# One product of a recommendation kernel's dense layer: float32 operands replaced by stacked halves in fp32r

## The chip, the cores and the metric

The kernel runs on one core of one Trainium2 chip. The metric is the device time of one execution in microseconds (us), lower is better; the median of three executions stands for a kernel.

## The reference

For a batch of 1,024 examples, 40 table lookups give an embedding `e` of 40 fields by 16. Three layers of field interactions follow, and then a small dense network:

```python
x = e
for k in (k0, k1, k2):                                # each layer has 128 outputs
    x = einsum('bhd,bmd,ohm->bod', x, e, k)
    outputs.append(sum(x, axis=-1))                   # z1, z2, z3: [1024, 128] each
h = concatenate([z1, z2, z3, dense_ctx], axis=1)      # 384 + 16 columns
h = maximum(h @ W_top1 + b_top1, 0)                   # 400 -> 512
h = maximum(h @ W_top2 + b_top2, 0)                   # 512 -> 256
y = h @ W_top3                                        # 256 -> 1
```

The change concerns one part of `h @ W_top1` alone: the 16 columns of `dense_ctx` times the last 16 rows of `W_top1`.

## The kernel before

The batch is cut into 8 tiles of 128 examples, a tile into 4 groups of 32, a group into 4 chunks of 8 examples (128 pairs of example and embedding column). The first and the last tile are written out; the six between run in a loop. The five engines run programs of their own and meet at semaphores. The order of work on each engine is written by hand: a group has 40 steps, every step of TensorE fills one bank `Y` of 512 columns, and other work is hung between steps by tables (`BLOCK_AT`, `Z3_AT`, `DENSE_AT`).

- TensorE makes the second layer: for each chunk ten banks `Y`, each by three products of 512 columns in fp32r (`xH*k1H`, `xH*k1L`, `xL*k1H`, lines 713 to 715), where H is a value rounded to fp32r and L what is left of it. The first layer (line 621), the third (645, its sum `z3`), the helper product `G` (633) and the whole dense network are float32 products. A float32 product of the program stands in the trace as two matmul instructions, an fp32r product as one.
- ScalarE scales half of the banks (line 555), GpSimd adds these (352, 356) and also issues the table lookups (323); VectorE folds the other half into the sum (439) and makes the first layer's products (403).
- The dense network is made in `dense_output(n)`. The batch is cut into five pieces of columns: three of 256 and two of 128. Each piece has seven outputs: k = 0 to 3 are the four blocks of 128 of the first dense layer, 4 and 5 the second layer, 6 the last. The first four pieces (`n < BESIDE`) are worked in the last tile, between the banks, at the steps of `DENSE_AT`; the fifth piece comes after the last bank, and for it `dense_begin` issues the products that don't need `z2` and `z3` before the last `G` and `z3`.
- An output with k < 4 is the sum of four products in one bank: with `z1` (line 684), with `wide` (685), with `z2` (686) and `z3` (687). In the fifth piece the first two are lines 661 and 662.
- `wide` [128, 1536] holds `dense` (columns 0 to 1023) and `w1d` (columns 1024 to 1535). Only its rows 0 to 15 hold values; VectorE clears the rest at the start (line 390), and TensorE multiplies over all 128 rows.

```python
pe.matmul(ps, w1[:, 0, o], z1[:, b], start=True, stop=False)
pe.matmul(ps, w1d[:, o], dense[:, b], start=False, stop=False)
```

`G` is a large working tile. Before the first `copy_G` its room serves for inputs: `k1raw` (columns 0 to 5119) and `w0b` (5120 to 6015). At the start SyncE issues the loads of these, and then waits for the lookups of the first group (`store_rows`). The loads of `w1d` and `dense` stand later on SyncE, among the weights that only the tail of the kernel needs.

Of the kernel before, what the change touches and what calls it, by code (L numbers as in the profile page):

```python
# [46 lines left out]

LINE = 512
BESIDE = OUTPUTS * (len(PIECES) - 1)

# [19 lines left out]
def build(nc, ids, offs, table, ident_in, mask_in, k0a_in, k0b_in, k1_in, k2_in, w1_in, w1d_in,  # L70
# [4 lines left out]
    with ctx:  # L75
        def sb(name, shape, dt=f32, align=32):
            return ctx.enter_context(nc.sbuf_tensor(name, shape, dt, align_bytes=align))

        def sem(name):
            return ctx.enter_context(nc.semaphore(name))  # L80
# [21 lines left out]

        wide = sb("wide", [128, B + 512])
        dense, w1d = wide[:, 0:B], wide[:, B:B + 512]
# [19 lines left out]
        k1raw = Gflat[:, 0:M * H]  # L124
        w0b = Gflat[0:PR, M * H:M * H + BLOCKS * H]

        def bank(name):
# [18 lines left out]
        e_in = [sem("e_in0"), sem("e_in1")]  # L146
        wide_clear = sem("wide_clear")
        rep_in = [sem("rep_in0"), sem("rep_in1")]
        shift_in = [sem(f"shift_in{j}") for j in range(BLOCKS)]
# [65 lines left out]
        def _(sp):  # L215
# [5 lines left out]
            sp.dma_start(mask[:, :], mask_in).then_inc(consts_in, 16)  # L221
            sp.dma_start(k1raw, k1_in).then_inc(k1_loaded, 16)

            def store_rows(T, g):
# [83 lines left out]
            sp.dma_start(w1[:, :, :], w1_in).then_inc(tail_in, 16)  # L308
            sp.wait_ge(wide_clear, 1)
            sp.dma_start(w1d[0:D, :], w1d_in).then_inc(tail_in, 16)  # L310
            sp.dma_start(w2[:, :, :], w2_in).then_inc(tail_in, 16)
            sp.dma_start(dense[0:D, :], dense_in).then_inc(tail_in, 16)
            all_tiles(sp, tile)

            sp.wait_ge(tail_in, 128)
            sp.wait_ge(mlp_act, OUTPUTS * len(PIECES))
# [72 lines left out]
        def _(dve):  # L389
            dve.memset(wide[:, :], 0.0).then_inc(wide_clear, 1)  # L390
            dve.wait_ge(w0_in, 32)
# [82 lines left out]
            x_low(0, 0)  # L474
            sum_z1(0, 0)
            product(0, 1, 0)
            all_tiles(dve, tile)
# [6 lines left out]
        def _(act):  # L484
            act.preload_act_table(ACT.Relu)
            act.wait_ge(k1_loaded, 16)
            act.activation(k1H[:, :], k1raw, ACT.Copy).then_inc(k1_high, 1)

            def copy_eT(T, g):
# [36 lines left out]
            def activate(n):  # L526
                piece, k = divmod(n, OUTPUTS)
                lo, hi = PIECES[piece]
                w = hi - lo
                ps = pP[:, 0:w] if n < BESIDE else tail_bank(n)  # L530
                if n == 0:
                    act.wait_ge(tail_in, 128)
                act.wait_ge(mlp_ps, n + 1)
                if k < 4:
                    a = act.activation(h1[:, k, 0:w], ps, ACT.Relu, bias=b1[:, k:k + 1])
                elif k < 6:
                    a = act.activation(h2[:, k - 4, 0:w], ps, ACT.Relu, bias=b2[:, k - 4:k - 3])
                else:
                    a = act.activation(y[:, lo:hi], ps[0:1, :], ACT.Copy)
                a.then_inc(mlp_act, 1)  # L540
# [57 lines left out]
        def _(pe):  # L598
# [38 lines left out]
            def z3_part(T, m, bank):  # L637
                if m == 0:
                    pe.wait_ge(g_copied, TILE_CHUNKS * (T + 1))
                    pe.wait_ge(tail_in, 128)  # L640
                    if due(T):
                        pe.wait_ge(z3_ready, T)
                    if is_tile(T, TILES - 2):
                        pe.wait_ge(mlp_act, DENSE_FIRST)
# [19 lines left out]
            def dense_output(n):  # L664
# [4 lines left out]
                if n == 0:  # L669
                    pe.wait_ge(tail_in, 128)  # L670
                    pe.wait_ge(z3_ready, TILES - 2)
# [184 lines left out]
```

## Time and profile before

| what | value |
|---|---|
| device time, median of 3 (lowest, highest) | 1352.41 us (1351.15, 1352.86) |
| device time of the profiled execution | 1353.23 us |
| its span | 1351.1 us |
| TensorE matmul, busy | 1299.8 us (96%) |
| TensorE weight loads, busy | 980.8 us (73%) |
| VectorE, busy | 1110.5 us (82%) |
| ScalarE, busy | 812.7 us (60%) |
| GpSimd, busy | 1030.2 us (76%) |
| mean granted clock of TensorE | 0.991 of full speed |

A share of busy time is a mean over the whole span. Matmuls overlap in the trace (a matmul's length holds its way through the array), so the time that one costs is read from the distance between the starts of neighbours, not from its length.

### The profile page before, as it was taken

How to read it: one execution, taken by the hardware profiler on the slowest of the kernel's cores; microseconds unless marked ns; L12 is line 12 of the kernel's file. 1: busy time of each engine (PE TensorE's matmuls, PEld its weight loads, DVE VectorE, ACT ScalarE, POOL GpSimd, SP SyncE). 2: the span in 40 equal slices, each digit the busy share in tenths (PEclk: the TensorE clock that was granted, in tenths of full speed). 3: DMA queues.
4: the chain of work that ended last, by engine and by line, in shares of the span. 5: the costliest groups of instructions: out<-in, count | busy, mean ns of one | idle time of the engine just before them, and what ended most of it. 6: DMA issues, size and time to landing. Idle time of an engine off the chain costs nothing.

```text
span 1351.1 us, 26009 instructions
## 1 busy us (share of the span) xinstructions
PE 1299.8 (96%) x5556; PEld 980.8 (73%) x5556; DVE 1110.5 (82%) x2979; ACT 812.7 (60%) x2805; POOL 1030.2 (76%) x870
## 2 busy tenths in 40 slices
PE   1689999999999999999999999999999999999998
PEld 1457777777777777777777777777777777777786
DVE  3379999888898988888899888888998888776663
ACT  1356666666666666666666666666666665655562
POOL 7598888888888888888888878888888887643341
PEclk9799999999999999999999999999999999999998
DMA  5532222222222222221222222222222222120000
GB/s 171 196 73 68 70 70 64 55 68 59 48 65 67 69 61 58 67 62 41 65 68 69 58 58 69 59 44 64 70 70 53 62 62 54 49 59 10 3 1 1
DMA packets 136319, 83.73 MB, mean 62 GB/s; under 512 B 94191, under 2 KB 104687, under 8 KB 135936
## 3 DMA queue, kind: packets, MB, share of 16 engines
q1 hardware_dynamic: 125952, 79.89, 21.1%
q0 software_dynamic: 10240, 2.64, 2.4%
q14 instruction: 108, 0.88, 0.2%
q8 instruction: 19, 0.31, 0.1%
HBM read 75.91 MB, written 3.94 MB: 59 GB/s over the span
## 4 chain that ended last, share of the span: by engine, by line
PE 85%; POOL 7%; issue 4%; ACT 2%; DVE 1%; DMA 1%; SPq 0%; ACTq 0%; POOLq 0%; DVEq 0%
PE Y L713 20%; PE Y L715 19%; PE Y L714 19%; PE pX L621 13%; PE pG L633 5%; PE pP L645 5%; POOL rows L323 3%; POOL acc L356 3%; ACT scaled L555 1%; PE pP L691 1%; PE pG L645 1%; DVE acc L439 1%; POOL acc L352 1%; PE pP L686 0%; PE pP L687 0%
## 5 line engine op out<-in xcount | busy, mean ns | idle before, releaser
L555 ACT ACTIVATE scaled<-Y,eT 128x128 f32<-128x128 f32 x2560 | 731.6, 371 | 481.1 <-PE Y L715 477.6
L439 DVE SCALAR_TENSOR_TENSOR acc<-Y,eT,acc 128x128 f32<-128x128 f32 x2560 | 711.8, 342 | 168.1 <-PE Y L715 117.8
L713 PE MATMUL Y<-k1H,xH 128*128 128x512 f32 x1280 | 635.0, 496 | 10.8 <-DVE acc L439 8.6
L356 POOL TENSOR_TENSOR acc<-acc,scaled 128x512 f32<-128x512 f32 x384 | 506.8, 1320 | 71.1 <-ACT scaled L555 52.6
L715 PE MATMUL Y<-k1H,xL 128*128 128x512 f32 x1280 | 504.7, 394 | 0.0
L714 PE MATMUL Y<-k1L,xH 128*128 128x512 f32 x1280 | 503.0, 393 | 0.0
L323 POOL DMA_INDIRECT rows<-in_table,idx x300 | 302.3, 1008 | 48.6 <-issue 24.7
L713 PEld LDWEIGHTS Y<-k1H,xH 128*128 128x128 f32 x1280 | 242.3, 189 | 110.2 <-issue 47.7
L714 PEld LDWEIGHTS Y<-k1L,xH 128*128 128x128 f32 x1280 | 243.3, 190 | 85.2 <-issue 50.6
L352 POOL TENSOR_TENSOR acc<-scaled 128x512 f32<-128x512 f32 x128 | 178.6, 1395 | 163.9 <-ACT scaled L555 163.0
L715 PEld LDWEIGHTS Y<-k1H,xL 128*128 128x128 f32 x1280 | 241.0, 188 | 55.6
L403 DVE TENSOR_TENSOR prod<-prod,eRep 120x512 f32<-120x512 f32 x224 | 251.1, 1121 | 16.0 <-DMA prod<-e 16.0
L621 PE MATMUL pX<-prod,w 120*128 120x512 f32 x448 | 232.7, 602 | 7.1 <-DVE prod L403 6.9
L423 DVE TENSOR_REDUCE x<-acc 128x128 f32<-128x512 f32 x128 | 137.5, 1075 | 15.6 <-issue 10.7
L645 PEld LDWEIGHTS pP<-G,k 128*128 128x128 f32 x560 | 105.4, 188 | 28.8
L621 PEld LDWEIGHTS pX<-prod,w 120*128 120x128 f32 x448 | 83.7, 192 | 33.0 <-DVE prod L403 14.2
L645 PE MATMUL pP<-G,k 128*128 (+1 forms) x560 | 107.1, 272 | 0.0
L633 PE MATMUL pG<-eBlk,x 128*128 128x328 f32 x256 | 92.1, 441 | 2.3 <-DVE x L423 2.2
L511 ACT ACTIVATE G<-pG 128x328 f32 (+1 forms) x128 | 59.1, 462 | 8.8 <-PE pG L633 8.8
L633 PEld LDWEIGHTS pG<-eBlk,x 128*128 128x128 f32 x256 | 48.1, 189 | 13.3 <-DVE x L423 2.9
L774 PE MATMUL pP<-ident 128*128 128x128 f32 x16 | 3.8, 429 | 27.0 <-DMA eRep<-e 27.0
L323 POOL DMA_INDIRECT rows<-in_table,idx_all x20 | 24.9, 1247 | 6.1 <-issue 5.8
(70 smaller groups left out, 292.0 us busy)
## 6 DMA issues: line engine op xcount, KB each, us to landing
prod<-e SPq DMA_DIRECT2D x224, 240.0 KB
eRep<-e SPq DMA_DIRECT2D x32, 240.0 KB
rows<-in_table,idx POOLq DMA_INDIRECT x300
eBlk<-eT SPq DMA_DIRECT2D x256, 10.0 KB
e<-rows SPq DMA_DIRECT2D x192, 20.0 KB
G<-in_k SPq DMA_DIRECT2D x1, 2560.0 KB, 11.5
mixed<-e SPq DMA_DIRECT2D x64, 40.0 KB
k<-in_k SPq DMA_DIRECT2D x1, 2560.0 KB, 8.7
```

Source lines behind the costliest of these rows:

```text
L323: pool.indirect_dma_start(rows[:, half, q, :], None, table, bass.IndirectOffsetOnAxis(which, 0)).then_inc(gathered[half], 16)
L352: pool.tensor_tensor(total, scaled[:, 0, :], scaled[:, 1, :], ALU.add).then_inc(add_done, 1)
L356: pool.tensor_tensor(total, total, scaled[:, i, :], ALU.add).then_inc(add_done, 1)
L403: dve.tensor_tensor(prod[:, j, :], prod[:, j, :], eRep[:, g % 2, :], ALU.mult).then_inc(prod_ready, 1)
L439: dve.scalar_tensor_tensor(total, Y[s % RING][:, q * H:(q + 1) * H], eT[:, g % 2, c, m:m + 1], total, ALU.mult, ALU.add).then_inc(stt_done, 1)
L555: o = act.activation(scaled[:, a, q * H:(q + 1) * H], Y[s % RING][:, q * H:(q + 1) * H], ACT.Copy, scale=eT[:, g % 2, c, m:m + 1])
L621: pe.matmul(pX1[:, :], w0[:, j, :], prod[:, j, :], start=j == 0, stop=j == BLOCKS - 1).then_inc(prod_used, 1)
L633: pe.matmul(pG[:, 0:GCOLS], x2[:, t % 2, :], eBlk[:, g % 2, c, :, :].rearrange("n b m -> n (b m)"), start=True, stop=True).then_inc(g_ps, 1)
L645: a = pe.matmul(bank[:, 0:TILE_B], k2[:, m, :], G[:, bass.ds(T % 2, 1), m, :].rearrange("h one b -> h (one b)"), start=m == 0, stop=m == M ...
L713: pe.matmul(y_, xH[:, half, x], k1H[:, w], start=True, stop=False)
L714: pe.matmul(y_, xH[:, half, x], k1L[:, w], start=False, stop=False)
L715: return pe.matmul(y_, xL[:, half, x], k1H[:, w], start=False, stop=True)
```

## The change

`wide` becomes an fp32r tile. The values go first into `wide_raw`, a float32 region of 1,536 columns of `G` (from column 6144), three times: `dense` and `w1d` into rows 0 to 15, 32 to 47 and 64 to 79. ScalarE copies all of `wide_raw` to `wide`, which rounds it to fp32r. VectorE then replaces two parts by what the rounding left: `dense` in rows 64 to 79, and `w1d` in rows 32 to 47. So the one product over 128 rows sums high*high (rows 0 to 15), high*low (32 to 47) and low*high (64 to 79), and the remaining rows are zero. The product of lines 685 and 662 keeps its place and its shape, now with fp32r operands, and so is one matmul instruction instead of two. The diff:

```diff
--- before.py
+++ after.py
@@ -46,6 +46,7 @@
 OUTPUTS = 7
 
 LINE = 512
+WIDE_AT = 6144
 BESIDE = OUTPUTS * (len(PIECES) - 1)
 
 
@@ -100,7 +101,9 @@
         e = mixed[0:2 * M, 0:NG].rearrange("p (two i n) -> p two i n", two=2, i=CHUNKS // 2)
         y = mixed[96:97, 0:B]
 
-        wide = sb("wide", [128, B + 512])
+
+
+        wide = sb("wide", [128, B + 512], f32r)
         dense, w1d = wide[:, 0:B], wide[:, B:B + 512]
 
         eT = sb("eT", [128, 2, CHUNKS, M])
@@ -123,6 +126,7 @@
         Gflat = G[:, :, :, :].rearrange("p a m b -> p (a m b)")
         k1raw = Gflat[:, 0:M * H]
         w0b = Gflat[0:PR, M * H:M * H + BLOCKS * H]
+        wide_raw = Gflat[:, WIDE_AT:WIDE_AT + B + 512]
 
         def bank(name):
             return ctx.enter_context(nc.psum_tensor(name, [128, 512], f32))
@@ -145,6 +149,9 @@
         e_stored = sem("e_stored")
         e_in = [sem("e_in0"), sem("e_in1")]
         wide_clear = sem("wide_clear")
+        wide_in = sem("wide_in")
+        wide_high = sem("wide_high")
+        wide_ready = sem("wide_ready")
         rep_in = [sem("rep_in0"), sem("rep_in1")]
         shift_in = [sem(f"shift_in{j}") for j in range(BLOCKS)]
         prep_ps = sem("prep_ps")
@@ -220,6 +227,10 @@
             sp.dma_start(ident[:, :], ident_in).then_inc(consts_in, 16)
             sp.dma_start(mask[:, :], mask_in).then_inc(consts_in, 16)
             sp.dma_start(k1raw, k1_in).then_inc(k1_loaded, 16)
+            sp.wait_ge(wide_clear, 1)
+            for row in (0, 32, 64):
+                sp.dma_start(wide_raw[row:row + D, 0:B], dense_in).then_inc(wide_in, 16)
+                sp.dma_start(wide_raw[row:row + D, B:B + 512], w1d_in).then_inc(wide_in, 16)
 
             def store_rows(T, g):
                 T, g = group_at(T, g)
@@ -306,13 +317,10 @@
             sp.dma_start(b2[:, :], b2_in).then_inc(tail_in, 16)
             sp.dma_start(w3[:, :], w3_in).then_inc(tail_in, 16)
             sp.dma_start(w1[:, :, :], w1_in).then_inc(tail_in, 16)
-            sp.wait_ge(wide_clear, 1)
-            sp.dma_start(w1d[0:D, :], w1d_in).then_inc(tail_in, 16)
             sp.dma_start(w2[:, :, :], w2_in).then_inc(tail_in, 16)
-            sp.dma_start(dense[0:D, :], dense_in).then_inc(tail_in, 16)
             all_tiles(sp, tile)
 
-            sp.wait_ge(tail_in, 128)
+            sp.wait_ge(tail_in, 96)
             sp.wait_ge(mlp_act, OUTPUTS * len(PIECES))
             sp.dma_start(out.rearrange("b one -> one b"), y).then_inc(stored, 16)
             sp.wait_ge(stored, 16)
@@ -387,7 +395,7 @@
 
         @block.vector
         def _(dve):
-            dve.memset(wide[:, :], 0.0).then_inc(wide_clear, 1)
+            dve.memset(wide_raw, 0.0).then_inc(wide_clear, 1)
             dve.wait_ge(w0_in, 32)
             w0flat = w0[:, :, :].rearrange("p j h -> p (j h)")
             dve.tensor_tensor(w0flat, w0flat, w0b, ALU.add).then_inc(w0_ready, 1)
@@ -473,6 +481,12 @@
                 product(0, 0, j)
             x_low(0, 0)
             sum_z1(0, 0)
+            dve.wait_ge(wide_high, 1)
+            for rows_, columns in ((slice(64, 64 + D), slice(0, B)),
+                                   (slice(32, 32 + D), slice(B, B + 512))):
+                part = wide[rows_, columns]
+                dve.tensor_tensor(part, wide_raw[rows_, columns], part.bitcast(f32),
+                                  ALU.subtract).then_inc(wide_ready, 1)
             product(0, 1, 0)
             all_tiles(dve, tile)
             sum_x2(ALL_CHUNKS - 2, TILE_CHUNKS - 2)
@@ -485,6 +499,8 @@
             act.preload_act_table(ACT.Relu)
             act.wait_ge(k1_loaded, 16)
             act.activation(k1H[:, :], k1raw, ACT.Copy).then_inc(k1_high, 1)
+            act.wait_ge(wide_in, 96)
+            act.activation(wide[:, :], wide_raw, ACT.Copy).then_inc(wide_high, 1)
 
             def copy_eT(T, g):
                 T, g = group_at(T, g)
@@ -529,7 +545,7 @@
                 w = hi - lo
                 ps = pP[:, 0:w] if n < BESIDE else tail_bank(n)
                 if n == 0:
-                    act.wait_ge(tail_in, 128)
+                    act.wait_ge(tail_in, 96)
                 act.wait_ge(mlp_ps, n + 1)
                 if k < 4:
                     a = act.activation(h1[:, k, 0:w], ps, ACT.Relu, bias=b1[:, k:k + 1])
@@ -637,7 +653,7 @@
             def z3_part(T, m, bank):
                 if m == 0:
                     pe.wait_ge(g_copied, TILE_CHUNKS * (T + 1))
-                    pe.wait_ge(tail_in, 128)
+                    pe.wait_ge(tail_in, 96)
                     if due(T):
                         pe.wait_ge(z3_ready, T)
                     if is_tile(T, TILES - 2):
@@ -667,7 +683,8 @@
                 b, w = slice(lo, hi), hi - lo
                 ps = pP[:, 0:w] if n < BESIDE else tail_bank(n)
                 if n == 0:
-                    pe.wait_ge(tail_in, 128)
+                    pe.wait_ge(tail_in, 96)
+                    pe.wait_ge(wide_ready, 2)
                     pe.wait_ge(z3_ready, TILES - 2)
                 if n == DENSE_FIRST:
                     pe.wait_ge(z3_ready, TILES - 1)
```

On SyncE's queue at the start, before: the last of the early loads, and the first stores of looked-up rows (`e`). "x6" counts equal rows.

```order
L220 DMA ident<-in_ident 128x128
L221 DMA mask<-in_mask 128x8
L222 DMA G<-in_k 128x5120
L231 DMA e<-rows 32x10x16 x6
L257 DMA eRep<-e 120x1x512
```

The same place of the changed kernel:

```order
L227 DMA ident<-in_ident 128x128
L228 DMA mask<-in_mask 128x8
L229 DMA G<-in_k 128x5120
L232 DMA G<-in_dense 16x1024
L233 DMA G<-in_w1d 16x512
L232 DMA G<-in_dense 16x1024
L233 DMA G<-in_w1d 16x512
L232 DMA G<-in_dense 16x1024
L233 DMA G<-in_w1d 16x512
L242 DMA e<-rows 32x10x16 x6
L268 DMA eRep<-e 120x1x512
```

Six loads now stand between the load of `k1` and the first store; the two later ones, among the weights of the tail, are gone.

On VectorE at the start, before (`w` is `w0`, `pX` the bank of the first layer, `z` is `z1`):

```order
L390 MEMSET wide 128x1536
L393 TENSOR_TENSOR w<-w,G 120x896
L395 TENSOR_TENSOR k1L<-G,k1H 128x5120
L403 TENSOR_TENSOR prod<-prod,eRep 120x512 x7
L409 TENSOR_TENSOR xL<-pX,xH 128x512
L415 TENSOR_REDUCE z<-pX 128x32
L403 TENSOR_TENSOR prod<-prod,eRep 120x512 x3
```

And in the changed kernel:

```order
L398 MEMSET G 128x1536
L401 TENSOR_TENSOR w<-w,G 120x896
L403 TENSOR_TENSOR k1L<-G,k1H 128x5120
L411 TENSOR_TENSOR prod<-prod,eRep 120x512 x7
L417 TENSOR_TENSOR xL<-pX,xH 128x512
L423 TENSOR_REDUCE z<-pX 128x32
L488 TENSOR_TENSOR wide<-G,wide 16x1024
L488 TENSOR_TENSOR wide<-G,wide 16x512
L411 TENSOR_TENSOR prod<-prod,eRep 120x512 x3
```

Two subtractions on 16 partitions stand between the first group's sum of `z1` and the second group's first product. On ScalarE one copy of 128x1536 stands between the rounding of `k1` and the first `eT`. On TensorE no row changes its place.

## Rows read from the trace of the kernel before

**Rows 1.** the page: busy time by engine, and the chain that ended last

```profile
PE 1299.8 (96%) x5556; PEld 980.8 (73%) x5556; DVE 1110.5 (82%) x2979; ACT 812.7 (60%) x2805; POOL 1030.2 (76%) x870
...
PE 85%; POOL 7%; issue 4%; ACT 2%; DVE 1%; DMA 1%; SPq 0%; ACTq 0%; POOLq 0%; DVEq 0%
```

**Rows 2.** three stretches: busy time of each engine (instructions), clock, DMA

```profile
core 0: us, PE busy (x) PEld busy (x) DVE busy (x) ACT busy (x) POOL busy (x), PEclk, DMA share, GB/s
900.00:1060.00 160.00, 159.88 (x684) 120.32 (x683) 143.09 (x383) 102.22 (x358) 133.01 (x113) 1.00 0.24 59
1130.00:1180.00 50.00, 50.00 (x229) 39.42 (x228) 36.12 (x103) 29.09 (x102) 34.23 (x31) 1.00 0.20 48
1280.00:1325.50 45.50, 45.40 (x220) 35.95 (x219) 31.04 (x98) 28.30 (x100) 21.89 (x17) 1.00 0.00 1
```

**Rows 3.** TensorE in order of time around the first dense output: start, length

```profile
1132.39 0.39 PE L715 MATMUL Y<-k1H,xL 128*128 128x512 f32 x1
1132.62 0.59 PE L684 MATMUL pP<-z,w 128*128 128x256 f32 x2
1133.05 0.59 PE L685 MATMUL pP<-wide 128*128 128x256 f32 x2
...
1134.57 0.40 PE L714 MATMUL Y<-k1L,xH 128*128 128x512 f32 x1
```

**Rows 4.** groups of matmuls by line and shape, TensorE, whole span

```profile
L685 PE MATMUL pP<-wide 128*128 128x256 f32 x24 | 7.1, 379 | 0.0
...
L685 PE MATMUL pP<-wide 128*128 128x128 f32 x8 | 1.5, 275 | 0.0
```

**Rows 5.** TensorE in order of time, an output of 128 columns

```profile
1307.29 0.39 PE L685 MATMUL pP<-wide 128*128 128x128 f32 x2
1307.52 0.39 PE L686 MATMUL pP<-z,w 128*128 128x128 f32 x2
```

**Rows 6.** weight loads (PEld) and matmuls in order of time, 1319 us

```profile
1319.38 0.19 PEld L713 LDWEIGHTS Y<-k1H,xH 128*128 128x128 f32 x1 [0.23 <-DVE acc L439]
...
1319.48 0.19 PEld L714 LDWEIGHTS Y<-k1L,xH 128*128 128x128 f32 x1
...
1319.71 0.39 PE L714 MATMUL Y<-k1L,xH 128*128 128x512 f32 x1
```

**Rows 7.** all engines in order of time after the last bank

```profile
1329.59 1.46 PE L633 MATMUL pG<-eBlk,x 128*128 128x328 f32 x2 [2.23 <-DVE x L423]
...
1331.58 11.40 PE L645 MATMUL pG<-G,k 128*128 128x128 f32 x80 [0.53 <-ACT G L511]
```

**Rows 8.** stretches near the end: TensorE busy (instructions), granted clock, DMA

```profile
1330.00:1331.00 1.00, 1.00 (x2) 0.50 0.00 0
1336.00:1337.00 1.00, 1.00 (x10) 0.88 0.00 0
1343.00:1351.10 8.10, 4.67 (x36) 1.00 0.01 3
```

**Rows 9.** all engines in order of time, the start

```profile
3.53 0.43 SPq L222 DMA_DIRECT2D G<-in_k  x1
...
15.07 4.47 ACT L487 ACTIVATE k1H<-G 128x5120 fp32r<-128x5120 f32 x1 [13.03 <-DMA G<-in_k]
...
18.72 2.87 SPq L231 DMA_DIRECT2D e<-rows  x6
...
19.57 5.49 DVE L395 TENSOR_TENSOR k1L<-G,k1H 128x5120 fp32r<-128x5120 f32 x1 [10.58 <-ACT k1H L487]
...
28.78 1.41 DVE L403 TENSOR_TENSOR prod<-prod,eRep 120x512 f32<-120x512 f32 x2 [3.72 <-DMA prod<-e]
...
35.35 0.30 ACT L496 ACTIVATE eT<-pG 128x160 f32<-128x160 f32 x1 [15.81 <-PE pG L611]
...
46.37 0.69 DVE L403 TENSOR_TENSOR prod<-prod,eRep 120x512 f32<-120x512 f32 x1 [6.49 <-DMA prod<-e]
...
51.73 1.28 POOL L352 TENSOR_TENSOR acc<-scaled 128x512 f32<-128x512 f32 x1 [13.79 <-ACT scaled L555]
```

## The prediction, made before the changed kernel ran

> **What bounds the kernel now.** I read the page first, then the busy time by stage, then TensorE instruction by instruction at the places of the change, and last the start of the program. The page gives TensorE 96% of the span, and the chain that ended last lies on TensorE for 85% of it [rows 1]. A mean says nothing of one stage, so the table by stage decides. In the steady tiles TensorE is busy 159.88 of 160 us. In the last tile, where the dense network is worked in, it is busy 50.00 of 50 us early on and 45.40 of 45.5 us at the end, while VectorE has 36.12 of 50 and 31.04 of 45.5 us, ScalarE less [rows 2]. The reader is to see that nothing but TensorE sets the pace from 1130 to 1325 us: a TensorE microsecond saved there is one saved at the end, as long as the others keep up. In the steady tiles VectorE does 143.09 us of work in 160 (89%) and TensorE still doesn't wait; in the last tile VectorE stands at 68 to 72%.
>
> **What a product costs now.** Lengths overlap, so I take distances between starts. Around the first dense output, the `z1` pair starts at 1132.62 and the `wide` pair at 1133.05: 0.43 us for a float32 product of 256 columns. The fp32r product of 512 columns ahead of them starts at 1132.39, thus takes 0.23 us. From 1132.62 to line 714 at 1134.57 are 1.95 us, which is four float32 products (1.72) and one fp32r product (0.23): changing between the two kinds costs nothing that shows [rows 3]. With 128 columns the float32 product takes 1307.52 - 1307.29 = 0.23, to two digits; half of the 256-column one would be 0.215, and I take 0.22 [rows 5]. In the last tile there are 24 + 8 instructions of line 685, two to a product: 12 products of 256 columns and 4 of 128 [rows 4].
>
> **What it costs as fp32r.** No row shows fp32r at 256 or 128 columns, so both ends are bounded. A float32 product of 256 columns takes 0.43 us, an fp32r one of 512 takes 0.23: per column that is 1.68 ns against 0.45, a factor of 3.7, so I read four passes against one. One pass of 256 columns is then 0.43 / 4 = 0.107 us. Two of these are 0.215, and the row for 512 shows 0.23, so each fp32r product has some 0.015 us more. Estimate for 256 columns: 0.107 + 0.015 = 0.123 us. The upper end is 0.23, that of 512 columns, if something fixed (the weight load) sets it; the lower end is 0.107. The weight load can be seen: where TensorE had stood still, the fp32r load of line 713 starts at 1319.38, the next load at 1319.48, and the second matmul at 1319.71, one product after it. A load is thus done after 0.10 us, and isn't the 0.23 [rows 6]. That is why I take the lower part of the range. With 128 columns one pass is 0.054 us, so the load's 0.10 would set the pace, and I take 0.11; the upper end is 0.22, no gain.
>
> The Trainium skill, page "TensorE: Matmul & The Clock Gate", sections "Back-to-back issue gap" and "LDWEIGHTS (loading the stationary operand)", gives N / 2.4 + 2.5 ns for a product at full clock, and a weight load of P / 1.2 ns for P columns. For 512 columns that is 216 ns, where the trace has 0.23 us; for the load 107 ns, where it has 0.10. By the page's figures (109 ns and 107 ns) the saving would be an estimated 12 x 0.321 + 4 x 0.113 = 4.3 us. The trace's longer product decides.
>
> **The sum in the last tile.** 12 x (0.430 - 0.123) = 3.68 us, and 4 x (0.22 - 0.11) = 0.44 us: 4.1 us. The ends: 12 x (0.43 - 0.23) + 0 = 2.4 us, and 12 x (0.43 - 0.107) + 4 x (0.22 - 0.10) = 4.4 us.
>
> **The other four products** (line 662, 128 columns, fifth piece) also shrink by 0.44 us in all. Right behind them TensorE stands still for 2.23 us until VectorE has the last `x2` [rows 7]. VectorE's own end does not depend on them, so this 0.44 us only widens the hole: worth nothing. Without that cover it would be 0.44 us more.
>
> **The start: SyncE.** The six new loads stand behind the load of `k1`, issued at 3.53. At 0.43 us each they are issued by about 6.6 us. The next thing on that queue is the first store, which went out at 18.72 since it waits for lookups [rows 9]. The clearing of the region is long done (VectorE does it first). So issuing costs nothing, with 12 us of cover. The loads carry 3 x 96 = 288 KB, a ninth of `k1`'s 2,560 (128 x 5120 floats). Behind `k1` in the same queue they don't delay it; if they are mixed with it, `k1` comes a ninth of its 11.5 us (3.53 to 15.07) later at most, 1.3 us. What is late then: ScalarE's rounding (15.07) and VectorE's `k1L` (19.57, 5.49 us, so done at 25.06). VectorE's next work after it came at 28.78 in the trace, so 1.3 us is covered there. But GpSimd's lookups are touched, and they set the start; see the rivals. The two removed later loads stood in front of a store that waits for lookups far longer: nothing.
>
> **The start: ScalarE.** The copy is 1536 / 5120 of `k1`'s 4.47 us [rows 9]: 1.34 us, from 19.5 or from the landing of the loads, if that is later. `k1` landed at 15.07; a ninth of its 11.5 us more for the six gives 16.4. ScalarE is idle until 35.35 [rows 9], so the copy, done by 21, has 14 us of cover.
>
> **The start: VectorE.** Two subtractions of 1024 and 512 columns, at `k1L`'s rate of 5.49 us for 5120 columns, are 1.10 + 0.55 = 1.65 us. They start when `z1` is summed (39.88), and the next product waited 6.49 us for its DMA, until 46.37 [rows 9]. Behind them are queued the second group's products, for which TensorE waits; they would be late only from 6.49 us on. Cost nothing.
>
> The Trainium skill, page "SBUF — State Buffer", section "Who interferes with whom", says that a VectorE operation with both inputs in SBUF shuts out a GpSimd operation that reads SBUF. The two subtractions are of this kind. GpSimd did nothing from 37.94 to 51.73 (13.79 us idle before that add), so there is nobody to shut out [rows 9], and the sum stays as it is, by the rule or without.
>
> **How the numbers follow.** The sum is made against the profiled execution, 1353.23 us, span 1351.1 and 2.1 around it: it would go to 1349.1. That execution was 0.8 us above the median of 1352.41, so the median should go to 1348.3. About 0.2% (2.7 us) is what a measurement of this kernel can tell from no change.
>
> **The rivals.**
> 1. *The product of 256 columns doesn't get below the 512-column one.* For it: no narrower fp32r product is in the trace. Against it: the load takes 0.10. It gives 2.4 us, 1350.0: within 0.2%. Chance 0.12.
> 2. *The gain turns into waits.* With fewer TensorE cycles per step VectorE or ScalarE may become late at single steps, above all at the last chunks, where TensorE already waits here and there (45.40 of 45.5) [rows 2]. If a half is lost, 2.05 us: 1350.4. Against it VectorE's 28 to 32% of free time. Chance 0.07.
> 3. *The product is as slow as before in fp32r, or isn't reached*: 1352.4. Chance 0.03.
> 4. *Slower: the clock at the end.* After the hole of 2.23 us the granted clock falls to 0.50 (1.2 GHz), and it is back within the microsecond from 1336, three quarters of which ran at full clock [rows 7, 8]. The hole now becomes 2.67 us, and it comes 4.1 us earlier. The product `z3` that follows is 11.40 us long, until 1342.98, and TensorE is then busy 4.67 us more [rows 7, 8]. Should the clock stay down to the end, the 6.7 us from 1336.2 to 1342.98 and these 4.67 would take twice as long: 11.4 - 4.1 = +7.3 us, 1359.7. It decides from 6.8 us lost (4.1 + 2.7), which is just when the clock comes back only behind `z3`. Against it, it came back in the midst of this same dense stretch. Chance 0.05. The other way, with no fall at all, half of the 6.6 us at 0.50 is won: 1345.0, chance 0.03.
> 5. *The start shifts.* While VectorE makes `k1L`, one lookup of GpSimd takes 5.76 us [rows 9]. If `k1` lands up to 1.3 us later, another lookup is hit; one lookup's length (0.95 us) is what can be lost or won: 1347.3 to 1349.3. It changes the size, not the sign.
>
> **Chances and range.** My forecast, 3.4 us or more, has 0.70. With the no-fall case (0.03) and 0.02 of rival 2, where little is lost, faster by over 0.2% has 0.75. Rivals 1 to 3 without that part, within 0.2%: 0.20. Rival 4, slower: 0.05. The range goes up to rival 1 and rival 2 with 0.8 us for the start, 1351.2, and down to the largest sum and a lookup, 1346.6.
>
> **What the profile would show.** TensorE's distance from the `wide` product to the next at 0.12 us in place of 0.43, in 12 places, with one instruction to a product; TensorE still 50.0 of 50 us busy in the last tile; the last `G` product some 4 us earlier against the first bank; ScalarE's copy done before 22 us and VectorE's first product of the second group still at 46.4 us. The prediction is wrong if the distance is 0.2 or more, if holes open on TensorE between 1130 and 1320 us, or if the second group's products start later.

## The result, and the profile after

The changed kernel takes 1346.18 us (median of 6, 1345.00 to 1347.09) against 1352.86 us of the kernel before (median of 6, 1351.15 to 1355.36). The ratio is 0.9953, with a 95% interval of 0.9941 to 0.9965: 6.4 us less, between 4.7 and 8.0. The prediction said 4.1 us less and a range from 1346.6 us; the direction was right, and the time is 0.4 us below the range.

The page of the changed kernel, to be read beside [rows 1]: TensorE stays at 96% and holds 86% of the chain.

```profile
PE 1291.3 (96%) x5536; PEld 977.0 (73%) x5536; DVE 1112.2 (83%) x2981; ACT 811.9 (60%) x2806; POOL 1028.0 (76%) x870
...
PE 86%; POOL 6%; issue 4%; DVE 2%; DMA 1%; ACT 1%; SPq 0%; DVEq 0%; POOLq 0%; ACTq 0%
```

Line numbers move by 7 to 17: the banks are lines 730 to 732, the `wide` product 702 and 678, VectorE's sum of `x2` 431, ScalarE's scaling 571.

**The first dense output** of the changed kernel, TensorE in order of time (start, length), against [rows 3]:

```profile
1131.20 0.39 PE L732 MATMUL Y<-k1H,xL 128*128 128x512 f32 x1
1131.43 0.65 PE L701 MATMUL pP<-z,w 128*128 128x256 f32 x2
1131.73 0.47 PE L702 MATMUL pP<-wide 128*128 128x256 f32 x1
1132.04 0.59 PE L703 MATMUL pP<-z,w 128*128 128x256 f32 x2
...
1133.13 0.39 PE L731 MATMUL Y<-k1L,xH 128*128 128x512 f32 x1
```

The last start before the four products is 1131.20, and with 0.23 us for that bank product they begin at 1131.43. Of the twelve outputs with 256 columns this one is the odd one out (1.70 us from line 701 to 731); the other eleven take 1.64 or 1.65 us, where before all twelve took 1.95 to 1.97. That is 0.31 us less for each. The recorded starts within the four (0.24 to 0.30, 0.31, 0.43) share this out among the neighbours, so only the whole distance is to be read. 1.64 less three float32 products (1.29) and a bank product (0.23) is 0.12 us for the fp32r product. With 128 columns, against [rows 5]:

```profile
1302.08 0.31 PE L702 MATMUL pP<-wide 128*128 128x128 f32 x1
1302.22 0.44 PE L703 MATMUL pP<-z,w 128*128 128x128 f32 x2
```

Here the distance from line 701 to the second bank product is 1.01 to 1.02 us in the four outputs, before 1.12 to 1.13: 0.11 us less for each.

**By stage.** The sums of `x2`, one for each of the 128 chunks, are marks that stand in both traces in equal order. Three stages of the changed kernel, by its marks of chunks 10, 109 and 126 and the last one (columns: stretch, its length, then busy time with instructions of TensorE, its weight loads, VectorE, ScalarE, GpSimd; then granted clock, DMA share, GB/s):

```profile
169.80:1124.30 954.50, 953.15 (x4068) 719.86 (x4066) 856.40 (x2302) 612.03 (x2138) 794.54 (x670) 1.00 0.25 62
1124.30:1317.00 192.70, 192.68 (x873) 150.29 (x872) 135.47 (x387) 113.75 (x394) 101.61 (x84) 1.00 0.11 28
1323.20:1344.40 21.20, 16.15 (x118) 14.73 (x118) 1.02 (x2) 3.50 (x10) 0.00 (x0) 0.92 0.00 1
```

And the same stages before:

```profile
168.50:1125.50 957.00, 955.92 (x4068) 719.03 (x4066) 857.33 (x2302) 613.57 (x2138) 796.61 (x670) 1.00 0.24 61
1125.50:1322.20 196.70, 196.67 (x888) 153.85 (x887) 135.28 (x386) 113.99 (x394) 101.64 (x84) 1.00 0.11 27
1328.50:1351.10 22.60, 17.53 (x118) 15.69 (x118) 1.02 (x1) 3.51 (x10) 0.00 (x0) 0.85 0.00 1
```

The mark of chunk 10 stands at 168.5 before and 169.8 now. So: the start +1.3 us; chunks 10 to 109, all but the first few of them in the looped tiles, which hold nothing of the change, 957.0 to 954.5, -2.5; chunks 109 to 126, in which all sixteen worked-in dense outputs lie, 196.73 to 192.65, -4.1; the end behind the last mark, 22.6 to 21.2, -1.4. From the mark of chunk 126 to the last one both take 6.28 us. Together -6.7, the difference of the spans (1351.1 and 1344.4). The forecast knew only one of these terms.

**The looped stage.** One turn from a tile to the next before, first ScalarE's, then GpSimd's, then VectorE's rows (start, length; in brackets the idle time before), with TensorE's wait for VectorE's product:

```profile
980.90 3.21 ACT L555 ACTIVATE scaled<-Y,eT 128x128 f32<-128x128 f32 x12 [2.51 <-PE Y L715]
...
983.24 1.29 POOL L352 TENSOR_TENSOR acc<-scaled 128x512 f32<-128x512 f32 x1 [0.73 <-ACT scaled L555]
...
981.31 1.05 DVE L423 TENSOR_REDUCE x<-acc 128x128 f32<-128x512 f32 x1 [2.06 <-issue]
...
983.31 1.76 DVE L403 TENSOR_TENSOR prod<-prod,eRep 120x512 f32<-120x512 f32 x1
...
985.13 0.30 PEld L621 LDWEIGHTS pX<-prod,w 120*128 120x128 f32 x2 [0.46 <-DVE prod L403]
...
990.62 1.09 DVE L423 TENSOR_REDUCE x<-acc 128x128 f32<-128x512 f32 x1
```

The same turn after:

```profile
979.55 3.20 ACT L571 ACTIVATE scaled<-Y,eT 128x128 f32<-128x128 f32 x12 [1.63 <-issue]
...
982.04 1.29 POOL L360 TENSOR_TENSOR acc<-scaled 128x512 f32<-128x512 f32 x1
...
980.82 1.07 DVE L431 TENSOR_REDUCE x<-acc 128x128 f32<-128x512 f32 x1 [2.04 <-issue]
...
982.84 1.05 DVE L411 TENSOR_TENSOR prod<-prod,eRep 120x512 f32<-120x512 f32 x1
...
989.44 1.08 DVE L431 TENSOR_REDUCE x<-acc 128x128 f32<-128x512 f32 x1
```

All engines turn. VectorE loses 2.04 to 2.06 us before its sum of `x2` in both. But ScalarE comes back 0.41 us ahead of that sum before (980.90 against 981.31), and 1.27 us ahead of it after. Before, its stall is 2.51 us, put down to TensorE; but the bank that it takes next, found by counting the banks from the start, was full at 978.42, when the stall had hardly begun. After, it is 1.63 us, put down to nothing ("issue"). GpSimd's add follows ScalarE: at 983.24 before, at the same time as VectorE's `prod` at 983.31, which then takes 1.76 us; after, it begins at 982.04, is nearly past when `prod` starts at 982.84, and `prod` takes 1.05. TensorE needs that `prod`: before, its first-layer product waited 0.46 us for it; after, it did not wait. The next sum comes 9.31 us after the first before, and 8.62 now. Over the five turns written so in the trace the distance was 9.30, 7.95, 9.12, 9.32 and 9.31 us before, and 8.50 to 8.62 after, and to the sum after that 16.95 to 17.66 before and 16.94 to 16.98 after: in four of five turns about 0.5 to 0.7 us is won.

The other turn, the one with 7.95 us, shows what the loss hangs on. ScalarE's stall is the longest there (2.72 us), yet nothing is lost, because the add comes just behind `prod`:

```profile
518.84 0.68 DVE L403 TENSOR_TENSOR prod<-prod,eRep 120x512 f32<-120x512 f32 x1
518.90 1.78 POOL L352 TENSOR_TENSOR acc<-scaled 128x512 f32<-128x512 f32 x1 [0.94 <-ACT scaled L555]
```

So the one that starts second is the one made long. `prod` takes 0.68 us when it starts first, 1.76 when the add started 0.07 us ahead of it, 1.05 when the add is 0.80 ahead and nearly done.

The Trainium skill, page "SBUF — State Buffer", section "Who interferes with whom", states that a VectorE instruction with two inputs in SBUF contends with a GpSimd instruction that reads SBUF, and that the order of issue decides which of the two is blocked. `prod` and the add are such a pair, and the 1.76 and 0.68 us of `prod` and the 1.78 us of the add agree with it.

**The end.** TensorE behind the last bank, and then its granted clock by microsecond (columns: stretch, length, busy, clock, DMA), against [rows 7, 8]:

```profile
1324.31 0.82 PE L649 MATMUL pG<-eBlk,x 128*128 128x328 f32 x2 [2.74 <-DVE x L431]
1325.66 10.66 PE L661 MATMUL pG<-G,k 128*128 128x128 f32 x80 [0.53 <-ACT G L527]
...
1327.00:1328.00 1.00, 1.00 (x7) 0.50 0.00 0
1328.00:1329.00 1.00, 1.00 (x7) 0.63 0.00 0
1329.00:1330.00 1.00, 1.00 (x11) 1.00 0.00 0
```

The hole grew from 2.23 to 2.74 us, as the four shorter `wide` products of the last piece leave it. The clock fell to 0.50 (1.2 GHz) behind it again, but was back in the microsecond from 1328, after some 3.4 us; before, after 6.6. The stage's mean clock is 0.92 against 0.85.

**The start**, against [rows 9] (GpSimd and TensorE left out):

```profile
6.42 0.42 SPq L233 DMA_DIRECT2D G<-in_w1d  x1
...
16.27 4.47 ACT L501 ACTIVATE k1H<-G 128x5120 fp32r<-128x5120 f32 x1 [14.24 <-DMA G<-in_k]
...
20.65 1.47 ACT L503 ACTIVATE wide<-G 128x1536 fp32r<-128x1536 f32 x1
20.77 5.49 DVE L403 TENSOR_TENSOR k1L<-G,k1H 128x5120 fp32r<-128x5120 f32 x1 [12.22 <-ACT k1H L501]
...
40.63 1.93 DVE L488 TENSOR_TENSOR wide<-G,wide 16x1024 fp32r<-16x1024 f32 x2
...
47.62 0.69 DVE L411 TENSOR_TENSOR prod<-prod,eRep 120x512 f32<-120x512 f32 x1 [5.06 <-DMA prod<-e]
```

The six loads were issued by 6.84 us, the rounding of `k1` began at 16.27 in place of 15.07, the copy took 1.47 us, and the two subtractions 1.93, ahead of the second group's `prod`, which came at 47.62 in place of 46.37.

### The profile page after: what moved, and what is told of

Its sections match the earlier page's. It is cut to its first block, busy times and chain, and to the rows that moved or that the text cites. A ratio compares the mean times of both kernels' runs of the same rounds, so it can differ in the third digit from the quotient of the medians.

```text
span 1344.4 us, 25977 instructions
## 1 busy us (share of the span) xinstructions
PE 1291.3 (96%) x5536; PEld 977.0 (73%) x5536; DVE 1112.2 (83%) x2981; ACT 811.9 (60%) x2806; POOL 1028.0 (76%) x870
## 4 chain that ended last, share of the span: by engine, by line
PE 86%; POOL 6%; issue 4%; DVE 2%; DMA 1%; ACT 1%; SPq 0%; DVEq 0%; POOLq 0%; ACTq 0%
PE Y L730 20%; PE Y L732 20%; PE Y L731 20%; PE pX L637 13%; PE pG L649 5%; PE pP L661 5%; POOL rows L331 3%; POOL acc L364 2%; DVE acc L447 1%; PE pP L708 1%; PE pG L661 1%; POOL acc L360 1%; PE pP L703 0%; ACT scaled L571 0%; PE pP L704 0%
## 5 line engine op out<-in xcount | busy, mean ns | idle before, releaser
L364 POOL TENSOR_TENSOR acc<-acc,scaled 128x512 f32<-128x512 f32 x384 | 506.6, 1319 | 68.9 <-ACT scaled L571 50.9
## 6 DMA issues: line engine op xcount, KB each, us to landing
G<-in_k SPq DMA_DIRECT2D x1, 2560.0 KB, 12.7
```

Source lines behind the costliest of these rows:

```text
L364: pool.tensor_tensor(total, total, scaled[:, i, :], ALU.add).then_inc(add_done, 1)
```

## The experiments

The question was where 2.5 us in a loop without the change came from, and whether the start and the end belong to the change. The theory: ScalarE's program has one instruction more ahead of the loop, and the place of the loop's code decides how long ScalarE stalls at each turn. The rival: the turn follows from the later start or the other engines' programs.

**One, two and eight ScalarE instructions ahead of the loop, nothing else**

```diff
             act.activation(k1H[:, :], k1raw, ACT.Copy).then_inc(k1_high, 1)
+            for i in range(1):              # 2 and 8 in the other two
+                act.activation(h2[:, 0, i:i + 1], k1raw[:, i:i + 1], ACT.Copy)
```

> The kernel before, with one extra ScalarE instruction of one column (a copy into a cell of h2 that is overwritten later) behind the rounding of k1; nothing else. Theory (the length of ScalarE's turn at the loop depends on how many instructions stand ahead of the loop): ScalarE resumes about 0.9 us earlier at each turn, as in the changed kernel (idle 1.6 us in place of 2.5), the chunks behind a turn come 0.7 us earlier at four of five turns, and the time falls by 2.4 us, to a ratio of 0.998. Rival (the turns moved for another reason: the later start, or VectorE's or SyncE's programs): turns as before, 9.3 us from the first to the second sum of x2, ratio 1.000.

> The kernel before with two such ScalarE instructions ahead of the loop. If only the position against a small step of instruction loading counts, the turn goes back to 2.5 us or takes a third value; if what counts is merely not being the old program, as with one: idle 1.6 us and ratio 0.998. Rival: 1.000 and turns as before.

> The kernel before with eight such ScalarE instructions ahead of the loop. The same question with a larger shift: a turn whose length changes step by step with the count speaks for the position of the loop's code, a turn of 2.5 us for chance. Eight short copies cost ScalarE under 2 us at a place where it is idle for 15.8 us, so nothing by themselves.

With one: 1350.96 us against 1352.34, ratio 0.9985 (0.9975 to 0.9994), so 2.0 us less, between 0.8 and 3.4. Chunks 10 to 109 take 954.6 us. The row of the turn, ScalarE:

```profile
978.43 3.34 ACT L557 ACTIVATE scaled<-Y,eT 128x128 f32<-128x128 f32 x12 [1.47 <-POOL acc L356]
```

With two: 954.4 us in the loop, the turns as with one, ratio 0.9987 (0.9974 to 1.0001). With eight the stall is in two pieces, the first as short as with one, the second after six scalings:

```profile
980.85 1.66 ACT L557 ACTIVATE scaled<-Y,eT 128x128 f32<-128x128 f32 x6 [1.77 <-issue]
982.93 1.66 ACT L557 ACTIVATE scaled<-Y,eT 128x128 f32<-128x128 f32 x6 [0.42 <-issue]
```

Its first to second sum of `x2` takes 8.93 to 9.09 us, the loop 956.3 us, and the ratio is 0.9996 (0.9984 to 1.0007). So an instruction that does no useful work takes 2.4 us from the loop, and seven more give 1.7 of them back. The theory's first prediction is met by the trace and the time; the rival's (turns as before, 1.000) is not.

**The copy moved from ScalarE to VectorE**

```diff
-            act.wait_ge(wide_in, 96)
-            act.activation(wide[:, :], wide_raw, ACT.Copy).then_inc(wide_high, 1)
...
+            dve.wait_ge(wide_in, 96)
+            dve.tensor_copy(wide[:, :], wide_raw).then_inc(wide_high, 1)
             dve.wait_ge(wide_high, 1)
```

> The changed kernel, with the copy that rounds wide moved from ScalarE to VectorE (ahead of the two subtractions, where VectorE is idle for 5 us). ScalarE's program is then that of the kernel before. Theory: the turns go back to those of before (idle 2.5 us, 9.3 us from the first to the second sum of x2), the last tile keeps its 4.1 us, so the ratio to before is about 0.9975 with the start 1.2 us late, against 0.9953 for the changed kernel. Rival (the turns moved because of the start or of the other engines' programs): the turns stay at 8.5 us, ratio 0.995.

1348.86 us, ratio 0.9972 (0.9962 to 0.9983): 3.8 us less than before, between 2.3 and 5.1. ScalarE at the turn, and the two stages:

```profile
983.23 3.21 ACT L571 ACTIVATE scaled<-Y,eT 128x128 f32<-128x128 f32 x12 [2.57 <-PE Y L732]
...
170.20:1127.80 957.60, 956.54 (x4068) 718.82 (x4066) 858.97 (x2302) 613.51 (x2138) 794.67 (x670) 1.00 0.25 61
1127.80:1320.50 192.70, 192.67 (x873) 150.26 (x872) 135.46 (x387) 114.03 (x394) 101.72 (x84) 1.00 0.11 28
```

The stall is 2.57 us again and the loop 957.6 us, while the last chunks keep their 192.7. This is the change with the turn of the kernel before, and its 3.8 us are the forecast's 4.1.

**Sixteen and 48 instructions, and eight on VectorE instead**

```diff
             act.activation(k1H[:, :], k1raw, ACT.Copy).then_inc(k1_high, 1)
+            for i in range(16):             # 48 in the other
+                act.activation(h2[:, 0, i:i + 1], k1raw[:, i:i + 1], ACT.Copy)
```

```diff
             sum_z1(0, 0)
+            for i in range(8):
+                dve.memset(h2[:, 0, i:i + 1], 0.0)
             product(0, 1, 0)
```

> The kernel before with 16 one-column ScalarE copies ahead of the loop. Read from the profile alone. Theory (the position of the loop's code decides where ScalarE stalls while it turns): the stall of the turn is again split otherwise than with 0 (2.5 us in one piece), 1 or 2 (1.65 us) and 8 (1.75 us, then 0.4 us a little later); its second piece lies still later, or is gone. Rival (any extra instruction gives the same short turn, and 8 was an outlier): 1.65 us and 8.5 us from the first to the second sum of x2.

> The kernel before with 48 such copies ahead of the loop, for the same question: by position, yet another place or size of the stall, possibly longer than 2.5 us in total; by the rival, 1.65 us and 8.5 us.

> The kernel before with 8 VectorE instructions of one column ahead of the loop, ScalarE's program untouched. VectorE also stalls at each turn (2.06 us, named issue) ahead of the first sum of x2. If position counts there as well, that 2.06 changes; the changed kernel with 2 more VectorE instructions showed 2.04. ScalarE's stall should stay at 2.5 us and the first to second sum of x2 near 9.1 to 9.3, since ScalarE's program is the old one.

One execution each: 1353.52, 1351.00 and 1350.69 us, which says little by itself; the turns say more. With 16, ScalarE stalls longest:

```profile
984.87 3.21 ACT L557 ACTIVATE scaled<-Y,eT 128x128 f32<-128x128 f32 x12 [3.73 <-PE Y L717]
...
986.07 0.50 PE L715 MATMUL Y<-k1H,xH 128*128 128x512 f32 x1 [1.29 <-ACT scaled L557]
```

It starts 0.86 us behind the first sum of `x2` (984.01), not ahead of it, and the loop takes 958.9 us. The loss has another way here: `prod` starts ahead of the add and takes 0.68 us at all five turns, but TensorE itself now waits 0.98 to 1.37 us for ScalarE to free a bank. I had expected the second piece to move on or go, and got one long piece. With 48 the turn is the short one again (1.50 to 1.74 us, loop 954.3), where I had looked for another place or size: one count more of this kind can't tell a step from a period. With eight VectorE instructions the loop takes 957.0 us and ScalarE's stall is 2.33 to 2.57, as before, and VectorE's own stays at 2.05 to 2.23. So it is ScalarE's program that counts, and not just any change.

**The product in float32 with all the preparation kept**

```diff
-                pe.matmul(ps, w1d[:, o], dense[:, b], start=False, stop=False)
+                pe.matmul(ps, w1d[:, o].bitcast(f32), dense[:, b].bitcast(f32), start=False,
+                                  stop=False)
```

> The changed kernel with all its preparation (six loads, ScalarE's copy, two subtractions), but the product itself read as float32 again (two matmul instructions). Theory: the last 17 chunks take 196.7 us again, as before; the turns keep the short form, 954.5 us from chunk 10 to 109; the preparation costs 0 to 0.9 us at the start. So 4.1 us slower than the changed kernel, and 2.4 us less whatever the start costs faster than before: ratio 0.998 to 0.999. Rival (the fp32r product is worth more than its 4.1 us, and the rest of the 6.4 is its doing too): ratio 1.000 and 957 us in the loop.

Both places of the product are changed so. 1350.99 us against 1353.00, ratio 0.9981 (0.9972 to 0.9991): 2.6 us less, between 1.2 and 3.8. The three stages:

```profile
169.00:1123.30 954.30, 953.06 (x4068) 720.40 (x4066) 856.68 (x2302) 611.96 (x2138) 794.42 (x670) 1.00 0.25 62
1123.30:1320.10 196.80, 196.78 (x889) 153.97 (x888) 135.31 (x387) 113.73 (x394) 101.54 (x84) 1.00 0.11 27
1326.40:1346.00 19.60, 14.69 (x118) 13.28 (x118) 0.99 (x1) 3.50 (x10) 0.00 (x0) 1.00 0.00 1
```

The loop is short (954.3), the last chunks are as before (196.8). The mark of chunk 10 stands at 169.0, within what kernels without the six loads show. Everything but the matmul's kind thus gives the 2 to 3 us of the turn, and the matmul's kind gives 4.1 of stage time.

**The changed kernel with 16 ScalarE instructions in all**

```diff
             act.activation(wide[:, :], wide_raw, ACT.Copy).then_inc(wide_high, 1)
+            for i in range(15):
+                act.activation(h2[:, 0, i:i + 1], k1raw[:, i:i + 1], ACT.Copy)
```

> The changed kernel with 15 one-column ScalarE copies more ahead of the loop, so 16 instructions more than before. Theory (position of ScalarE's loop): the turns take the long form of the kernel before with 16 copies, 958.9 us from chunk 10 to 109 in place of 954.5, while the last 17 chunks stay at 192.6: 4.4 us slower than the changed kernel, ratio to before 0.9985. The gain of the matmul is then almost hidden by something that does no work. Rival (the changed kernel's loop is short for another reason than ScalarE's position): 954.5 us, ratio 0.995.

1352.01 us, ratio 0.9995 (0.9985 to 1.0004).

```profile
169.40:1128.40 959.00, 952.80 (x4068) 720.89 (x4066) 856.62 (x2301) 611.96 (x2138) 793.61 (x670) 1.00 0.25 61
1128.40:1321.10 192.70, 192.68 (x873) 150.40 (x872) 135.69 (x387) 113.86 (x394) 101.63 (x84) 1.00 0.11 28
```

959.0 us in the loop and 192.7 behind it, both as expected: the whole gain of the matmul is there, and the time, no longer to be told from that of before, doesn't show it. The ratio was expected at 0.9985, which is the edge of the interval; by the two stages it should be 2.1 us less (-4.1 and +2.0), measured were 0.7 (-0.5 to 2.0).

**The six loads issued later**

```diff
-            sp.wait_ge(wide_clear, 1)       # behind the load of k1
-            for row in (0, 32, 64):
-                ...
             load_shifts(0, 0, 2, BLOCKS)
+            sp.wait_ge(wide_clear, 1)
+            for row in (0, 32, 64):
+                ...
...
             x_high(0, 0)
+            act.wait_ge(wide_in, 96)
+            act.activation(wide[:, :], wide_raw, ACT.Copy).then_inc(wide_high, 1)
             all_tiles(act, tile)
```

> The changed kernel with its six early loads issued behind the first group's loads (before SyncE waits for the second group's lookups, from about 30.5 us), and ScalarE's copy behind the first xH. Still one more ScalarE instruction ahead of the loop. Theory (the loads mixed into k1's transfer hold k1 back by 1.2 us): the rounding of k1 starts near 15 us again in place of 16.2, and the first chunks come up to 0.8 us earlier; the loop's turns stay at 8.5 us, the last tile at 192.6 us: ratio 0.995 to 0.9945 to before. Rival (the start is set by lookups and the clock, not by k1): k1 earlier, but the chunks where they were, ratio as the changed kernel, 0.995. A third way: the late loads collide with the stores of the second group and make the start later, ratio 0.996.

1348.69 us, ratio 0.9980 (0.9970 to 0.9990): worse than the changed kernel's 0.9953. The start (ScalarE, SyncE's queue, VectorE):

```profile
14.60 4.47 ACT L501 ACTIVATE k1H<-G 128x5120 fp32r<-128x5120 f32 x1 [12.56 <-DMA G<-in_k]
...
32.79 0.42 SPq L308 DMA_DIRECT2D G<-in_w1d  x1
...
37.69 0.69 DVE L411 TENSOR_TENSOR prod<-prod,eRep 120x512 f32<-120x512 f32 x1 [1.00 <-DMA prod<-e]
...
39.57 2.85 SPq L238 DMA_DIRECT2D e<-rows  x6
40.46 0.60 ACT L520 ACTIVATE xH<-pX 128x512 fp32r<-128x512 f32 x1 [5.37 <-PE pX L637]
```

`k1` is early again (14.60), as expected, but that wins nothing: the last `prod` of the first group and its `xH` slip (37.69 and 40.46, against 36.77 and 38.68 in the changed kernel), the stores of the second group go out at 39.57 in place of 37.28, its `prod` at 50.74, and chunk 10 at 172.1. The third way of the expectation came true, larger than I had it. The loop (954.4) and the last chunks (192.6) are as in the changed kernel.

**All marks together** (us; start is the mark of chunk 10, end what lies behind the last mark, clock the mean granted clock in it):

```
kernel               start   10-109  109-126  end   clock at the end
before               168.5   957.0   196.7    22.6  0.85
before_act1          168.8   954.6   196.8    19.7  1.00
before_act2          169.9   954.4   196.7    22.6  0.85
before_act8          169.6   956.3   196.8    21.1  0.92
before_act16         169.7   958.9   196.7    19.8  1.00
before_act48         168.8   954.3   196.7    22.7  0.84
before_dve8          166.2   957.0   196.7    22.7  0.84
changed kernel       169.8   954.5   192.6    21.2  0.92
after_copy_on_dve    170.2   957.6   192.6    21.2  0.92
after_product_f32    169.0   954.3   196.8    19.6  1.00
after_act16          169.4   959.0   192.7    22.6  0.85
after_late_loads     172.1   954.4   192.6    19.6  1.00
```

The two stages in the middle hardly vary within their kind, and the two outer ones vary by themselves. The end takes 19.6 to 22.7 us with equal code, by where the clock falls and returns: the 1.4 us between the two first profiles are no property of the change. The start takes 166.2 to 169.9 us without the six loads and 169.0 to 170.2 with them: 1.3 us between the two first profiles can't be told from this spread, and a cost of up to about a microsecond stays open.

## Why the prediction was wrong

- *TensorE sets the pace in the last tile, so a microsecond saved there is one at the end*: right. The matmuls became 12 x 0.31 + 4 x 0.11 = 4.2 us shorter, and the stage 4.1 us. No gain turned into waits (rival 2).
- *An fp32r product of 256 columns takes 0.123 us, one of 128 columns 0.11*: right, 0.12 and 0.11. Rival 1, the fixed 0.23, is out. The load seen in [rows 6] was the row that decided it.
- *The four products of the fifth piece are worth nothing*: right. They went from 0.22 us to 0.11, and the hole behind them from 2.23 to 2.74 us.
- *The start costs nothing*: the bound of 1.3 us on `k1`'s delay was met nearly in full (1.2 us), so the loads are mixed with `k1`'s transfer and don't stand behind it. ScalarE's and VectorE's additions were covered as said, the copy by 22.1 us, the subtractions by 42.6. That the start as a whole is free isn't shown; in the two profiles the second group's first product was 1.25 us later, which the prediction had named as a sign against it, and the spread of equal code is larger.
- *The clock at the end* (rival 4): kernels with equal tail code show it falling for long, for short or not at all (0.84 to 1.00 in the table); neither of the rival's cases is the change's doing. But the spread that it makes, 3 us between profiles of equal code, belonged in the range for a median of a few executions, and I took 1351.1 us of a single trace as the kernel's.
- *The start shifts* (rival 5): no second lookup was hit. The one beside `k1L` took 6.19 us in place of 5.76, and the last lookup of the group ended at 34.62 in place of 35.19. The 5.76 us, which the prediction gives to [rows 9], isn't among these rows; it is the lookup at 20.12 in the trace of before.
- *The range*: its lower end doesn't follow from the terms named for it. 1352.41 less the largest sum (4.4) and a lookup (0.95) is 1347.1; 1346.6 takes a further 0.44 us, the products of the fifth piece, which the same text put at nothing. The measured 1346.18 lies below both.
- **The step that failed** is "the start: ScalarE", where the copy "has 14 us of cover". It was priced as work in time, and as such it cost nothing. It is also one instruction more ahead of a loop, and so moved the loop's code; that was worth -2.5 us in stage time, six tenths of the forecast. The forecast has no term for it and no rival. In the trace of before it could have been seen that ScalarE stalls 2.5 us at each turn against a bank of TensorE that had long been full; that this hangs on the count of instructions could not.
- The sum closes within the intervals: 4.1 us forecast and found, and 2.4 us (954.6 against 957.0 by one dummy instruction) give 6.5 us; measured were 6.4 (4.7 to 8.0). Taken apart by experiment: without the turn's gain 3.8 us (2.3 to 5.1), without the matmul's 2.6 (1.2 to 3.8).

What is shown is that the stall depends on how many instructions stand ahead of the loop in ScalarE's program. What makes the stall itself is only in part to be seen: the queue that loads instructions carried seven packets of 8 KB within 7 us at each of the five turns of the kernel before, and few otherwise. The 10 us from 976 and the 60 us from 900:

```profile
q14 instruction: 7, 0.06, 1.8%
...
q14 instruction: 5, 0.04, 0.3%
```

For which engine a packet was, the trace doesn't say, so that ScalarE waits for its own is argued and not shown. The Trainium skill, page "Runtime: NRT & Kernel Launch", section "Instruction fetch mechanics", says that a taken branch whose target is outside the window of loaded instructions forces a fetch before execution can go on. The loads at the turns, the stall's change with the number of ScalarE's instructions alone (0, 1, 2, 8, 16, 48), and its two pieces at eight agree with this; why 48 is as good as 1, the runs don't say.

No tried version beats the changed kernel: it happens to have ScalarE's loop at a good place.

## What to carry to other kernels

Look at the distances, not the lengths. In these traces an fp32r product of 512, 256 and 128 columns costs 0.23, 0.12 and 0.11 us, and a weight load 0.10. Stacking the halves in unused rows kept it to one such product, which took 0.12 us in place of 0.43. Before crediting a change of some microseconds in a kernel with a hardware loop, compare stages that the change doesn't touch: one instruction more ahead of the loop took 2.4 us from this kernel's looped stage, and sixteen added 1.9. And a control with a dummy instruction is worth it wherever a change adds or removes instructions on an engine that others wait for at the turn.

## What the runs showed of the hardware that was not expected

- ScalarE's stall at the turn of the loop: 2.5 us with its old program, 1.5 to 1.8 with 1, 2 and 48 instructions more, 1.75 and 0.4 in two pieces with 8, 3.4 to 3.8 in one piece with 16. VectorE's, 2.0 to 2.4 us, did not change with 2 or 8 instructions.
- A delay of 0.9 us on ScalarE reached TensorE as 0.7 us by two steps: GpSimd's add slid over VectorE's product, and made it 1.76 us long in place of 1.05. Where the add began just behind the product, an even longer stall (2.72 us) cost nothing, and the add took 1.78 us in place of 1.29.
- Loads of 288 KB issued behind one of 2,560 KB in the same queue held it back by 1.2 us (11.5 to 12.7 us from issue to landing), about their share of the bytes (1.3 us).
- 288 KB of loads among the first group's, where the engines wait for DMA, cost 2.3 us at chunk 10 in the two profiles (169.8 to 172.1), and the ratios agree with a loss (0.9980 against 0.9953), while 288 KB at the very start cost at most about one.
